# Channel-mix weight issued after two row tiles, more zero products, mix activations in PSUM

## The edit

The issue of the channel-mix weight (768 KB) moves from the start to after two row tiles have been gathered, and what was issued after all four tiles now follows it at once. The 64-row parts of the attention weights become a tensor of their own without zero rows (128 KB), and w_qkv shrinks from 672 to 416 KB. Two more zero products run at the start and one after the first two transposes. The mix activations are scaled in place in PSUM, half 1 in banks 1 and 2. The transposes of half 1 move between the third and the fourth chunk of half 0. The low parts of the gate weight move from VectorE to GpSimd, and with those of the input weight ahead of the mix's inverse roots; ScalarE's high parts move ahead accordingly.

```diff
+        qkv_b = sb("qkv_b", [CB, KB_PAD])
-        mix_a, mix_b = sb("mix_a", [P, T]), sb("mix_b", [P, T])
-        def ln_banks():
-            return ps[:, 0], ps[:, 6]
+        def ln_banks(event):
+            return (ps[:, 1], ps[:, 2]) if event == "mix1" else (ps[:, 0], ps[:, 6])
...
# sync
             sp.dma_start(qkv_w[:], w_qkv).then_inc(qkv_in, 16)
             sp.dma_start(ident[:], ident_in_dram).then_inc(ident_in, 16)
+            sp.dma_start(qkv_b[:], w_qkv_b).then_inc(qkv_b_in, 16)
+            sp.wait_ge(gathered[1], 16)
             sp.dma_start(raw_kf[:], w_kf).then_inc(kf_in, 16)
-            sp.wait_ge(gathered[NT - 1], 16)
             sp.dma_start(raw_rf[:], w_rf).then_inc(rf_in, 16)
...
# gpsimd
             weigh_state(1, st_num, "G_num", half(0))
+            low_part(rf_w, raw_rf, rf_high, rf_low, 0)
+            low_part(rf_w, raw_rf, rf_high, rf_low, 1)
+            low_part(in_w, raw_in, in_high, in_low, 0)
+            low_part(in_w, raw_in, in_high, in_low, 1)
             inv_sqrt("mix0")
             inv_sqrt("mix1")
+            square(0)
             second_residual(0)
             second_residual(1)
-            square(0)
-            low_part(in_w, raw_in, in_high, in_low, 0)
-            low_part(in_w, raw_in, in_high, in_low, 1)
             square(1)
...
# scalar: mix_activation_a
-                affine(mix_a[:, c], ln_banks()[0][:, c], slice(0, P), LN2_W).then_inc(mix_a_ready, 1)
+                x = ln_banks(f"mix{h}")[0][:, c]
+                affine(x, x, slice(0, P), LN2_W).then_inc(mix_a_ready, 1)
                 act.wait_ge(mix_a_ready, h + 1)
-                a.activation(act_a[:, 0, c], mix_a[:, c], ACT.Identity).then_inc(high_ready, 1)
+                a.activation(act_a[:, 0, c], x, ACT.Identity).then_inc(high_ready, 1)
...
             invert("B")
-            act.wait_ge(z_ready, nth(NUMS, "B"))
-            a.activation(zB_rev[:], zB[:, ::-1], ACT.Identity).then_inc(zb_rev_ready, 1)
-            a.preload_act_table_set("gelu_and_others")
-            mix_activation_a(0)
             act.wait_ge(rf_in, 16)
             high_parts(rf_w, raw_rf, rf_high)
             act.wait_ge(in_in, 16)
             high_part(in_w, raw_in, in_high, 0)
-            for m in range(NH):
+            act.wait_ge(z_ready, nth(NUMS, "B"))
+            a.activation(zB_rev[:], zB[:, ::-1], ACT.Identity).then_inc(zb_rev_ready, 1)
+            high_part(in_w, raw_in, in_high, 1)
+            a.preload_act_table_set("gelu_and_others")
+            mix_activation_a(0)
+            for m in range(3):
                 take_ring(f"kf0.{m}")
             mix_activation_a(1)
+            for m in range(3, NH):
+                take_ring(f"kf0.{m}")
             take_ring("gate0")
-            high_part(in_w, raw_in, in_high, 1)
...
# vector: mix_split
+                mix_a, mix_b = ln_banks(f"mix{h}")
-                after(affine(mix_b[up, c], ln_banks()[1][up, c], up, LN2_W + 1))
+                after(affine(mix_b[up, c], mix_b[up, c], up, LN2_W + 1))
...
             normalise("mix1")
-            low_parts(rf_w, raw_rf, rf_high, rf_low)
             mix_split(1)
...
# tensor
-                mm(key_a[:, c], qkv_w[low, B_ROWS + KA:B_ROWS + KA + P], x_b[low, c], start=False, stop=True)\
+                pe.wait_ge(qkv_b_in, 16)
+                mm(key_a[:, c], qkv_b[:, KA:KA + P], x_b[low, c], start=False, stop=True)\
...
-                if event != "mix0":
+                if event[:3] == "ffn":
                     pe.wait_ge(low_ready, 2 * e)
...
-            keep_warm(ps[:, 5], 20)
+            keep_warm(ps[:, 5], 22)
             pe.wait_ge(ident_in, 16)
             turn_tokens(0)
             turn_tokens(1)
+            keep_warm(ps[:, 5], 1)
             pe.wait_ge(qkv_in, 16)
             keys_a(0)
...
             pe.wait_ge(kf_low, 2)
-            chunks("kf", 0, kf_w)
+            chunks("kf", 0, kf_w, range(3))
             transposes("mix1")
+            chunks("kf", 0, kf_w, range(3, NH))
             pe.wait_ge(rf_low, 2)
             gate_rows(0)
```

More of the change, by code:

```diff
@@ L21, with tower @@
 LN1_W, LN1_B, LN2_W, LN2_B, DECAY, FIRST, B_IN = 0, 2, 4, 6, 8, 10, 12
-KA, VA, RA, VB_RB, KB_PAD, B_ROWS, KB_BOTH = 0, 128, 256, 384, 512, 704, 1216
-def tower(nc, ids_in_dram, table, vecs_in_dram, ident_in_dram, w_qkv, w_wo, w_kf, w_rf, w_vf, w_in, w_out, out):
+KA, VA, RA, VB_RB, KB_PAD, KB_BOTH = 0, 128, 256, 384, 512, 704
+def tower(nc, ids_in_dram, table, vecs_in_dram, ident_in_dram, w_qkv, w_qkv_b, w_wo, w_kf, w_rf, w_vf, w_in, w_out, out):
     T, C = out.shape
@@ L33, in tower @@
     HT = T // 2
-    assert T == 512 and C == 192 and CB == 64 and HID == 6 * P and w_qkv.shape[1] == KB_BOTH + P
+    assert T == 512 and C == 192 and CB == 64 and HID == 6 * P and w_qkv.shape[1] == KB_BOTH + P and w_qkv_b.shape == (CB, KB_PAD)
     LN = ["mix0", "mix1", "ffn0", "ffn1"]
@@ L135, in tower @@
         ids_in, vecs_in, ident_in, qkv_in = sem("ids_in"), sem("vecs_in"), sem("ident_in"), sem("qkv_in")
+        qkv_b_in = sem("qkv_b_in")
         kf_in, rf_in, in_in = sem("kf_in"), sem("rf_in"), sem("in_in")
@@ L352, in mix_activation_a @@
                 act.wait_ge(t_filled, nth(LN, f"mix{h}"))
-                affine(mix_a[:, c], ln_banks()[0][:, c], slice(0, P), LN2_W).then_inc(mix_a_ready, 1)
+                x = ln_banks(f"mix{h}")[0][:, c]
+                affine(x, x, slice(0, P), LN2_W).then_inc(mix_a_ready, 1)
                 act.wait_ge(mix_a_ready, h + 1)
-                a.activation(act_a[:, 0, c], mix_a[:, c], ACT.Identity).then_inc(high_ready, 1)
+                a.activation(act_a[:, 0, c], x, ACT.Identity).then_inc(high_ready, 1)
             def ffn_high(h):
-                c, (bank_a, bank_b) = half(h), ln_banks()
+                c, (bank_a, bank_b) = half(h), ln_banks(f"ffn{h}")
                 act.wait_ge(t_filled, nth(LN, f"ffn{h}"))
@@ L489, in after @@
                 dve.wait_ge(dve_step, step(ins))
[L491 to L496, removed]
             def tile_statistics(src, j):
@@ L836, in projection_b @@
             def projection_b(bank, first, filled):
-                mm(bank, qkv_w[low, B_ROWS + first:B_ROWS + first + P], x_b[low, :], start=False, stop=True)\
+                mm(bank, qkv_b[:, first:first + P], x_b[low, :], start=False, stop=True)\
                     .then_inc(filled, 1)
             def transposes(event):
-                e, h, (bank_a, bank_b) = LN.index(event), int(event[-1]), ln_banks()
+                e, h, (bank_a, bank_b) = LN.index(event), int(event[-1]), ln_banks(event)
                 pe.wait_ge(normed_ready, e + 1)
-                if event != "mix0":
+                if event[:3] == "ffn":
                     pe.wait_ge(low_ready, 2 * e)
@@ L1036 @@
     "ids": ((P, 4), I32), "table": ((8000, 192), F32), "vecs": ((P, 18), F32), "ident": ((P, 192), F32),
-    "w_qkv": ((P, 1344), F32), "w_wo": ((P, 3, 192), F32), "w_kf": ((P, 2, 768), F32),
+    "w_qkv": ((P, 832), F32), "w_qkv_b": ((64, 512), F32), "w_wo": ((P, 3, 192), F32), "w_kf": ((P, 2, 768), F32),
     "w_rf": ((P, 2, 192), F32), "w_vf": ((P, 6, 192), F32), "w_in": ((P, 2, 768), F32), "w_out": ((P, 6, 192), F32),
@@ L1061, in lay_out @@
     small = np.zeros((64, 64), np.float32)
-    over = np.concatenate([*low_b, wk[P:, P:], small], axis=1)
-    under = np.concatenate([*(np.zeros_like(b) for b in low_b), small, wk[P:, P:]], axis=1)
-    qkv = np.concatenate([*tall_a, none, wk[:P, P:], none, np.concatenate([over, under])], axis=1)
+    both = np.concatenate([np.concatenate([wk[P:, P:], small], axis=1), np.concatenate([small, wk[P:, P:]], axis=1)])
+    qkv = np.concatenate([*tall_a, none, wk[:P, P:], none, both], axis=1)
     cols = []
@@ L1073, in lay_out @@
         "ident": np.ascontiguousarray(np.concatenate([eye, eye[:, :64]], axis=1)),
-        "w_qkv": np.ascontiguousarray(qkv), "w_wo": halves(i["L0_attn_Wo_a"].T), "w_kf": rows2(i["L0_attn_Wk_f"].T),
+        "w_qkv": np.ascontiguousarray(qkv),
+        "w_qkv_b": np.ascontiguousarray(np.concatenate(low_b, axis=1)), "w_wo": halves(i["L0_attn_Wo_a"].T), "w_kf": rows2(i["L0_attn_Wk_f"].T),
         "w_rf": rows2(i["L0_attn_Wr_f"].T), "w_vf": tall(i["L0_attn_Wv_f"].T), "w_in": rows2(i["L0_ffn_in_weight"].T),
```

## What the kernel has to compute

```python
h = table[x]                                   # 512 x 192 on a core
def block(x):
    h = ln(x) * ln1_w + ln1_b
    k, v, sr = h @ Wk_a.T, h @ Wv_a.T, sigmoid(h @ Wr_a.T)
    y = bi_wkv(decay / T, first / T, k, v)     # two scans over the tokens, forward and backward
    x = x + sr * y @ Wo_a.T
    h = ln(x) * ln2_w + ln2_b
    kf = square(relu(h @ Wk_f.T))              # 192 -> 768
    return x + sigmoid(h @ Wr_f.T) * (kf @ Wv_f.T)
h = h + block(layernorm(h))
h = h + gelu(layernorm(h) @ in_weight.T + in_bias) @ out_weight
```

## Baseline

| | us |
|---|---|
| median of 3 runs | 95.05 (94.91 to 95.11) |
| the profiled execution's own time | 95.67 |
| its span, slowest core (core 1) | 93.7 |
| span of the fastest core (core 6) | 87.5 |
| TensorE busy on core 1 | 76.9 (82%) |
| VectorE / ScalarE / GpSimd busy | 52.2 / 38.9 / 33.1 |

### One profiled run, no edit

One profiled execution on the slowest core, in us unless ns is written; L12 is line 12 of the kernel. 1 busy time (PEld: TensorE's weight loads), 2 busy tenths in 40 slices (PEclk: granted clock), 3 DMA queues, 4 the chain that ended last, 5 costly groups with the idle time before them and its releaser, 6 DMA issues.

```text
span 93.7 us, 1090 instructions; the slowest of 8 cores (87.5 to 93.7 us)
## 1 busy us (share of the span) xinstructions
PE 76.9 (82%) x366; PEld 58.2 (62%) x366; DVE 52.2 (56%) x128; ACT 38.9 (41%) x76; POOL 33.1 (35%) x37
## 2 busy tenths in 40 slices
PE   0599205979999999999995698299999999999990
PEld 0478004444432333587973596199999898999980
DVE  2500079089949799995579908962156494310111
ACT  5001003362595979961507469134202338365000
POOL 1376055009500999930024499722203002000000
PEclk9999995555569999999999999966999999999999
DMA  0798339985000000000000000000000000010111
GB/s 4 79 269 241 128 47 228 227 319 228 0 0 0 3 0 0 0 7 0 0 0 3 0 0 0 0 0 0 7 0 0 0 0 0 0 49 0 41 43 42
DMA packets 2213, 4.60 MB, mean 49 GB/s; under 512 B 586, under 2 KB 1432, under 8 KB 2208
## 3 DMA queue, kind: packets, MB, share of 16 engines
q1 hardware_dynamic: 2016, 4.44, 17.8%
q0 software_dynamic: 192, 0.10, 0.4%
HBM read 4.43 MB, written 0.39 MB: 52 GB/s over the span
## 4 chain that ended last, share of the span: by engine, by line
PE 64%; DVE 15%; DMA 10%; issue 3%; POOL 3%; ACT 1%; POOLq 0%; DVEq 0%
PE ps L934 15%; DMA h<-in_table,rows 8%; PE ps L874 8%; PE ps L837 3%; PE ps L834 3%; PE ps L817 3%; PE ps L822 2%; PE ps L863 2%; DVE stats L500 2%; PE ps L827 2%; DVE act_a L558 2%; PE ps L860 2%; DVE act_b L553 2%; DMA ids<-in_ids 2%; PE ps L828 2%
## 5 line engine op out<-in xcount | busy, mean ns | idle before, releaser
L891 PE MATMUL ps<-still 128*128 128x512 f32 x28 | 8.8, 469 | 3.4 <-DVE still L713 3.4
L256 POOL TENSOR_TENSOR ln_rstd<-ln_arg,minus_half 128x2 f32<-128x2 f32 x4 | 2.8, 700 | 19.6 <-DVE ln_arg L520 19.6
L891 PEld LDWEIGHTS ps<-still 128*128 128x128 f32 x28 | 6.4, 232 | 4.8 <-DVE still L713 3.4
L934 PE MATMUL ps<-vf_w,hid 128*128 128x192 f32 x48 | 8.3, 326 | 0.0
L934 PE MATMUL ps<-out_w,hid 128*128 128x192 f32 x48 | 8.1, 326 | 0.0
L934 PEld LDWEIGHTS ps<-out_w,hid 128*128 128x128 f32 x48 | 7.8, 190 | 0.0
L934 PEld LDWEIGHTS ps<-vf_w,hid 128*128 128x128 f32 x48 | 7.7, 190 | 0.0
L417 ACT ACTIVATE hid<-ps 128x256 f32<-128x256 f32 x12 | 4.6, 385 | 7.3 <-PE ps L863 7.3
L419 ACT ACTIVATE hid<-ps,vecs 128x256 f32<-128x256 f32 x12 | 5.7, 476 | 4.5 <-PE ps L871 3.5
L706 DVE TENSOR_TENSOR resid<-ps,resid 128x192 f32<-128x192 f32 x4 | 1.4, 356 | 9.0 <-PE ps L934 9.0
L297 POOL DMA_INDIRECT h<-in_table,rows x4 | 4.2, 1056 | 3.9 <-issue 3.9
(11 more groups left out here) (164 smaller groups left out, 212.9 us busy)
## 6 DMA issues: line engine op xcount, KB each, us to landing
raw_kf<-in_w_kf SPq DMA_DIRECT2D x1, 768.0 KB, 8.7
raw_in<-in_w_in SPq DMA_DIRECT2D x1, 768.0 KB, 7.9
qkv_w<-in_w_qkv SPq DMA_DIRECT2D x1, 672.0 KB, 6.8
vf_w<-in_w_vf SPq DMA_DIRECT2D x1, 576.0 KB, 8.8
out_w<-in_w_out SPq DMA_DIRECT2D x1, 576.0 KB, 9.8
out<-resid SPq DMA_DIRECT2D x4, 96.0 KB, 1.6
wo_w<-in_w_wo SPq DMA_DIRECT2D x1, 288.0 KB, 4.8
raw_rf<-in_w_rf SPq DMA_DIRECT2D x1, 192.0 KB, 2.9
```

What stands on the lines that cost most here:

```text
L891: mm(bank, still[:, 0:P], still[:], start=True, stop=True)
L934: ins = mm(o, hid[:, m, j * P:(j + 1) * P], w[:, m, :], start=(m == 0), stop=(m == NH - 1))
```

## A guess before measuring

Bound by the start's wait for table rows and the hand-over from mix half 0 to half 1: 95.05 - 2.7 - 2.5 - 0.8 - 4.9 = 84.2, stated as 84.5 us, range 82.3 to 88.0.

## Timing with the edit

Faster: a run takes 6.0% less time than it did.

The changed kernel takes 89.28 us, the median of 4 runs (88.67 to 89.95), against 94.98 us (94.91 to 95.11) before: a ratio of 0.940, 95% interval 0.932 to 0.948. It is faster by 5.7 us; 84.5 us had been forecast, with 88.0 as the upper bound.

A forecast was written before the change was run, and what follows sets the result against it.

The forecast's parts named there:

- The start: From kernel start to the identity products: waiting for table rows while weights are in flight; 6.0 us forecast as gain.
- First tiles earlier: Row gather at the start: 896 KB less weight ahead of the rows, first transposes near 11.7 us, 2.7 us gained.
- From the first transposes on as on the fastest core: First transposes to identity products: slowest core, needing 22.1 us, follows at least the fastest core's 19.6; 2.5 us less.
- the strongest way to the other side: Start and hand-over: channel-mix weight delays rows 3 and 4, GpSimd's subtractions undo the hand-over's gain; about 95.6 us, slower 0.03.
- The clock that holds: First transposes to identity products: a clock that holds throughout wins 0.8 us more, limited by VectorE's scans.
- The hand-over: Mix half 0 to half 1: earlier transposes and GpSimd subtractions moved away, slow half 0 subtraction included; 4.9 us gained.
- the loss in and behind the hand-over: Mix half 0 to half 1: TensorE idle 2.5 of 4.7 us, then 4.9 us at clock 0.65, 1.7 lost.
- the slow subtraction in half 0: Half 0 of the channel mix: one 64x256 subtraction took 1.12 us, its twin 0.42; 0.7 us gained.
- The small terms: Added work costs little: zero products in pauses, ScalarE's copies in a 2.7 us wait, GpSimd done just before 47.7.

## Review

### Why the forecast of 84.5 us was too low by 4.8 us

**The cause of the outcome.** The 5.7 us come nearly all from the hand-over between the two halves of the channel mix: from the identity products, by which TensorE sums the attention states, to the first channel output, the first product behind half 1 of the mix, the slowest core needed 29.5 us before and 24.2 after, 5.3 us less. The start, where 6.0 us had been forecast, gave about half a microsecond: with the start of the change alone the kernel took 94.91 us against 95.28, and with all weights issued as before (the channel-mix weight at the start, the rest behind all four row tiles) the changed kernel took 89.86 us against 89.28.

**First tiles earlier: right, with more than was said.** The forecast had the first transposes at 11.7 us, since fewer weights share the DMA engines with the first rows. They started at 10.91.

**From the first transposes on as on the fastest core: the step that failed.** The forecast took 2.5 us off the 22.1 us from the first transposes to the identity products; the slowest core needed 25.1 (10.91 to 36.01), 3.0 us more. The sum had followed two row tiles and left the other two out. The weights, issued at 8.1 us when two tiles had landed, came into the DMA engines together with the fourth gather, which then took 7.8 us in place of 2.4. The fourth tile landed at 12.9 to 15.9 us, later than the 10.4 to 12.0 before. VectorE, whose order has the third tile and the first scan behind that tile, waited 4.86 us on the slowest core; TensorE waited 3.49, and its granted clock fell to 0.50, the lower of its two levels (1.2 GHz), as before. Of the 3.5 us won at the first tiles, 1.1 was left when the last tile was transposed (18.11 us against 19.16), and 0.5 at the identity products. With the weights issued after four tiles instead, as the only edit, the fourth tile's statistics began at 10.6 to 11.0 us, the last core reached the identity products at 31.4 in place of 35.9, and the kernel took 86.12 us: that shows the cause. The forecast had named this as the strongest way to the other side, but put it together with two other misfortunes and priced it at 3%; the held-up rows came alone, and they were enough to take back nearly all that the start had won.

The Trainium skill ("DMA: Bandwidth & Descriptors", section "Queues, rings and completion order") says that each DMA engine takes turns between the queues it has work for, a whole packet of descriptors at a time. By that rule the gather would share the engines with the weights from its issue on; the trace has 106 to 231 of the weights' packet records (630 to 900 KB) ahead of the gather's first, which starts at 11.5 to 13.6 us over the cores, against 9.4 to 9.6 with the weights behind all four tiles. So if the 16 engines took turns here, the weights' turn was long, by estimate 7 to 14 records on each; whether that is what kept the gather back is not shown. The amount is near the 768 KB of the channel-mix weight, which was first in the queue; how much is due to it and how much to the five transfers behind it was not tried.

**The clock that holds, 0.8 us: not reached.** The forecast counted 0.8 us for a clock that holds through the start, limited by VectorE's scans. In the changed kernel it did not hold, so nothing came of it. With the weights after four tiles, three cores kept the full clock, and they ended at 80.0, 81.5 and 84.7 us, the fastest and the slowest of that run among them. On the slowest, VectorE's two residual operations took 3.67 us beside GpSimd's two subtractions of 3.58 us; on the fastest they took 0.67, since ScalarE and GpSimd had to wait for the weight and came after them. So a held clock is worth nothing by itself where another engine's wait takes its place.

**The hand-over: 4.9 us forecast, 5.3 measured, but only in part for the reason given.** Of the two parts of this term, the loss in and behind the hand-over was put at 4.2 us and came to 4.8 (from the first product of half 0 to the channel outputs 13.5 us before and 8.8 after); the slow subtraction in half 0 was put at 0.7 and came to 0.5 on the path (it took 1.10 us before and 0.43 after). The forecast gave the merit first to the earlier transposes, then to the GpSimd work taken away, and did not name the move to PSUM at all; that the sum came out near is in part luck. The runs turn this round. With the order of the transposes put back the stretch from the identity products to the channel outputs was 0.7 us longer (24.9), and the kernel took 90.08 us. With the order back and GpSimd's 1.8 us subtractions beside the split again, it took 90.20, with a stretch of 24.8: the move to PSUM protects VectorE's split of the activations by itself. With the order back, the activations in SBUF and the subtractions kept away, it took 90.50, with a stretch of 25.6: keeping them away protects it nearly as well. Either of the two is nearly enough, and only with neither, as before, is the whole loss there: 2.5 us of idle TensorE and 4.9 us at clock 0.65. What the order alone would give with neither was not tried.

The mechanism is VectorE waiting for GpSimd, and TensorE for VectorE. Before, a 64x256 cast from SBUF to SBUF took 1.42 us and ended 0.15 us after GpSimd's subtraction; the same cast out of PSUM took 0.43 in the middle of one. The cast of half 0 out of SBUF, with only GpSimd's small inverse root (128x2) beside it, took 0.30 us, so reading PSUM has a small price of its own. The Trainium skill ("SBUF — State Buffer", section "SBUF: two separate sides") says that GpSimd and those VectorE operations that run in a two-port mode, or have two SBUF inputs, share a pair of ports, and that this pair is an exclusive lock and its bandwidth is not split. This case's traces agree, with 3.67 against 0.67 us, 1.42 against 0.43, and 1.99 against 0.42.

**The small terms: right on the slowest core.** GpSimd's last subtraction ended at 46.7 us, ahead of the first inverse root at 47.2; nearly all of ScalarE's weight copies fitted before the reversed z, and the added zero products lay in pauses. On two other cores they did not: there the first transposes began at 11.26 us, right behind the last zero product, 0.65 and 0.81 us after their input was ready, where the rest need 0.15 to 0.26.

### What to carry to other kernels

When a transfer is released by a landing, look at what else is still in flight then: issuing after two of four freed the first two tiles and delayed the fourth, and the stage as a whole is as late as its last tile. Follow each engine's fixed order down to the last of a group of inputs before an earlier first one is counted as a gain. And where VectorE's critical operations may fall beside GpSimd's, reading the operand from PSUM can be worth as much as moving the GpSimd work away.

### What the runs showed of the hardware that was not expected

- A gather of 128 rows of 768 B took 2.4 to 2.5 us from issue to landing with no weights in flight beside it, and 5.0 to 7.8 us over the cores of the changed kernel, where 2.6 MB of weights were issued within 2 us of it. Its packets started 3.6 to 5.6 us after its issue there, and 1.6 to 1.7 us after it without the weights.
- Two VectorE operations out of SBUF, of which the first started 0.04 us after a GpSimd operation, were held by one GpSimd operation each: 1.89 and 1.86 us, together 3.67 us for what takes 0.67 alone, beside 3.58 us of GpSimd. Where the first started ahead of GpSimd it took 0.38 us, and only the second was held, for 1.87.
- With the weights behind all four tiles, the slowest core (84.7 us) and the fastest (80.0 us) both had the full granted clock throughout; what set them apart was a 1.22 us wait for a weight on the fastest, which kept two engines apart.
